# A graph layer with a routed FFN: visits planned from each window's first node, search products in two parts, expert rows added in the output

### Which function is being tuned?

```python
def gnn(h, W, att, src, dst):                 # h = layernorm(x)
    z = einsum('nd,hdf->nhf', h, W)
    es, ed = z . att[:, :F], z . att[:, F:]
    e = leaky_relu(es[src] + ed[dst], 0.01);  e = where(e == 0, -1000, e)
    alpha = softmax of e over the edges of one dst
    return segment_sum(alpha[..., None] * z[src], dst)
def ffn(x):                                   # x = layernorm(x)
    top_p, top_idx = top_k(softmax(x @ Wr + br), 2);  weights = top_p / top_p.sum()
    xn = layernorm(x, no affine);  xe = xn * ln_g[e] + ln_b[e]
    y = gelu(xe @ W1[e] + b1[e]) @ W2[e] + b2[e]          # for every expert e
    return sum over the two chosen of weights * y
x = x + gnn(layernorm(x), W, att, src, dst)
x = x + ffn(layernorm(x))
```

### What does the change do?

The search gets a column group 0 ahead of the 49: the first node of each of the 128-node windows. The products come in two parts (groups 0 to 21, then 22 to 49), each followed by its own `find_tiles`; the fetches of a part wait for that part. From group 0 alone `count_first` and one product with `ones` give all windows' starts, and `plan_visits` (the former planning code, moved) runs ahead of the counts of the other groups. `route` stores x in the output in place of `x2d`, the last window's 106 rows in two transfers; `experts` adds to the output with a bounds check (rows at or past 6250 are dropped), and the copy at the end is gone.

```diff
+    NC = NT + 1
+    PARTS = ((0, 22), (22, NC))
...
-            def find_tiles():
+            def find_tiles(part):
+                at = slice(*PARTS[part])
+                n = at.stop - at.start
+                dve.wait_ge(runs_found, part + 1)
+                found = sps[1 + part][:, 0:n * (RT + 1)].rearrange("p (w k) -> p w k", k=RT + 1)
...
+                K["tiles_at"].append(s.n)
+            def count_first():
+                dve.wait_ge(first_row_in, 16)
+                by_look(dve.tensor_tensor(less[:, 0, :], rowsI[:, 0, :], nodeF[:, 0:1].to_broadcast([P, P]), ALU.is_lt))
+                by_look(dve.tensor_reduce(first_at[:, :], less[:, 0, :], AX.X, ALU.add))
+                by_look(dve.scalar_tensor_tensor(out=first_at[:, :], in0=tile_of[:, 0:1], scalar=float(P), in1=first_at[:, :],
+                                                 op0=ALU.mult, op1=ALU.add))
+                by_look(dve.tensor_scalar(first_diag[:, :], K["ident"][:, 0:NT], first_at[:, 0:1], None, ALU.mult))
+                K["first_at"] = s.n
+            def plan_visits():
+                dve.wait_ge(spread, 1)
+                dve.tensor_copy(start[:, 0:NT], sps[3][:, 0:NT]).then_inc(look, s.one())
...
-            for c in range(3):
-                statistics(c)
+            statistics(0)
+            find_tiles(0)
+            statistics(1)
+            statistics(2)
             moments(0)
             normalize(0)
-            find_tiles()
+            count_first()
+            find_tiles(1)
             statistics(3)
             statistics(4)
             normalize(1)
...
             normalize(2)
+            plan_visits()
             count_edges(0)
+            count_edges(1)
             normalize(3)
-            count_edges(1)
+            count_edges(2)
             normalize(4)
-            count_edges(2)
             count_edges(3)
...
             pool.wait_ge(ids_out, 32)
-            pool.wait_ge(look, K["tiles_at"])
-            for w in range(NT):
-                pool.indirect_dma_start(
-                    out=rowsI[:, w, :], out_offset=None, in_=ids.rearrange("k (t e) -> (k t) e", e=P),
...
+            for part in range(2):
+                pool.wait_ge(look, K["tiles_at"][part])
+                for n in range(*PARTS[part]):
+                    landed = rows_in[(n - 1) // C] if n else first_row_in
+                    pool.indirect_dma_start(
...
             pool.wait_ge(planned, 1)
...
-            for w in range(NT):
-                mm = pe.matmul(sps[1][:, w * (RT + 1):(w + 1) * (RT + 1)], over[0:RUNS, w * P:(w + 1) * P], steps_up[:, :], start=True, stop=True)
-            mm.then_inc(runs_found, 1)
+            for part, (c0, c1) in enumerate(PARTS):
+                for n in range(c0, c1):
...
+                mm.then_inc(runs_found, 1)
...
+            chunk(0)
+            pe.wait_ge(look, K["first_at"])
+            pe.matmul(sps[3][:, 0:NT], K["ones"][:, :], first_diag[:, :], start=True, stop=True).then_inc(spread, 1)
+            with pe.Fori(1, NT // C) as c:
+                chunk(c)
...
-            pe.matmul(sps[2][:, 0:NT], from_first[:, :], at_node[:, :], start=True, stop=True).then_inc(spread, 1)
...
             for c in range(NT // C):
                 sp.wait_ge(x2_ready, c + 1)
-                sp.dma_start(K["x2d"][c * C * P:(c + 1) * C * P, :].rearrange("(t p) d -> p t d", p=P),
-                             X[:, c * C:(c + 1) * C, :]).then_inc(x2_out, 16)
+                full = min(C, NT - 1 - c * C)
+                sp.dma_start(out[c * C * P:(c * C + full) * P, :].rearrange("(t p) d -> p t d", p=P),
+                             X[:, c * C:c * C + full, :]).then_inc(x2_out, 16)
...
+            for p0, p1 in ((0, TAIL // 16 * 16), (TAIL // 16 * 16, TAIL)):
+                sp.dma_start(out[(NT - 1) * P + p0:(NT - 1) * P + p1, :], X[p0:p1, NT - 1, :]).then_inc(x2_out, 16)
...
             sp.wait_ge(y_added, 16 * T * ETL)
-            for c in range(OUT):
-                at = slice(c * NODES // OUT, (c + 1) * NODES // OUT)
-                sp.dma_start(out[at, :], K["x2d"][at, :]).then_inc(out_stored, 16)
-            sp.wait_ge(out_stored, 16 * OUT)
...
                     pool.indirect_dma_start(
-                        out=K["x2d"][:, :], out_offset=bass.IndirectOffsetOnAxis(ap=K["dest"][:, T * n + t:T * n + t + 1], axis=0),
-                        in_=y[:, n % B, t, :], in_offset=None, compute_op=ALU.add).then_inc(y_added, 16)
+                        out=out[:, :], out_offset=bass.IndirectOffsetOnAxis(ap=K["dest"][:, T * n + t:T * n + t + 1], axis=0),
+                        in_=y[:, n % B, t, :], in_offset=None, bounds_check=NODES - 1, oob_is_err=False,
+                        compute_op=ALU.add).then_inc(y_added, 16)
```

More of the change, by code:

```diff
@@ L123, in nodes_and_plan @@
         X = K["x2"]
-        K["moments_at"] = []
+        K["moments_at"], K["tiles_at"] = [], []
         wz = sb("wz", [P, KD, D + 2 * HEADS])
@@ L138, in nodes_and_plan @@
         srcI = sb("srcI", [RUNS, RE], I32)
-        nodeI = sb("nodeI", [P, NT], I32)
-        nodeF = sb("nodeF", [P, NT])
+        nodeI = sb("nodeI", [P, NC], I32)
+        nodeF = sb("nodeF", [P, NC])
         below = sb("below", [P, P])
@@ L143, in nodes_and_plan @@
         corner = sb("corner", [P, P])
-        from_first = sb("from_first", [P, P])
+        first_at = sb("first_at", [P, 1])
+        first_diag = sb("first_diag", [P, NT])
         heads = sb("run_heads", [RUNS, RT])
@@ L148, in nodes_and_plan @@
         steps_up = sb("steps_up", [RUNS, RT + 1])
-        lessT = sb("lessT", [P, NT, RT])
-        tile_of = sb("tile_of", [P, NT])
-        tile_ix = sb("tile_ix", [P, NT], I32)
+        lessT = sb("lessT", [P, NC, RT])
+        tile_of = sb("tile_of", [P, NC])
+        tile_ix = sb("tile_ix", [P, NC], I32)
         at_node = sb("at_node", [P, NT])
@@ L180, in nodes_and_plan @@
         marks = sb("marks", [P, 2, VB])
-        numberI = sb("numberI", [P, NT * P], I32)
-        over = sb("over", [P, NT * P])
+        numberI = sb("numberI", [P, NC * P], I32)
+        over = sb("over", [P, NC * P])
         rowsI = numberI[:, :].rearrange("p (w e) -> p w e", e=P)
@@ L210, in nodes_and_plan @@
         runs_found = sem("runs_found")
+        first_row_in = sem("first_row_in")
         rows_in = [sem(f"tile_rows_in{c}") for c in range(NT // C)]
         spread = sem("starts_spread")
+        next_up = sem("next_starts")
         step = sem("plan_step")
@@ L245, in _ @@
             by_look(dve.tensor_scalar(bound[:, :], bound[:, :], -1.0, None, ALU.add))
-            dve.wait_ge(made, 1)
+            dve.wait_ge(made, 2)
             dve.tensor_scalar(over[0:RUNS, :], numberI[0:RUNS, :], bound[:, 0:1], None, ALU.is_gt).then_inc(look, s.one())
@@ L251, in _ @@
             K["steps_at"] = s.n
+            dve.wait_ge(made, 4)
+            by_look(dve.tensor_copy(nodeF[:, :], nodeI[:, :]))
             dve.wait_ge(w_in, 16 * (KD + 1))
@@ L291, in normalize @@
                                       ALU.subtract, ALU.mult).then_inc(xn_ready, 1)
-            def find_tiles():
[L295 to L301, removed]
-                                                 op0=ALU.mult, op1=ALU.add))
-                by_look(dve.tensor_scalar(tile_of[:, :], tile_of[:, :], -1.0, 0.0, ALU.add, ALU.max))
-                by_look(dve.tensor_scalar(tile_ix[:, :], tile_of[:, :], float(ETILES), None, ALU.add))
-                K["tiles_at"] = s.n
+            def find_tiles(part):
[3 more added lines that the diff above has]
+                found = sps[1 + part][:, 0:n * (RT + 1)].rearrange("p (w k) -> p w k", k=RT + 1)
+                by_look(dve.tensor_tensor(lessT[:, at, :], found[:, :, 0:RT], nodeF[:, at].unsqueeze(2).to_broadcast([P, n, RT]), ALU.is_lt))
+                by_look(dve.tensor_reduce(tile_of[:, at], lessT[:, at, :], AX.X, ALU.add))
+                by_look(dve.scalar_tensor_tensor(out=tile_of[:, at], in0=found[:, :, RT], scalar=float(RT), in1=tile_of[:, at],
+                                                 op0=ALU.mult, op1=ALU.add))
+                by_look(dve.tensor_scalar(tile_of[:, at], tile_of[:, at], -1.0, 0.0, ALU.add, ALU.max))
+                by_look(dve.tensor_scalar(tile_ix[:, at], tile_of[:, at], float(ETILES), None, ALU.add))
+                K["tiles_at"].append(s.n)
@@ new lines, in _, with by_visit @@
+            plan = Tally()
+            def by_visit(ins):
+                ins.then_inc(step, plan.one())
+                dve.wait_ge(step, plan.n)
+            def plan_visits():
+                dve.wait_ge(spread, 1)
+                dve.tensor_copy(start[:, 0:NT], sps[3][:, 0:NT]).then_inc(look, s.one())
+                by_look(dve.memset(start[:, NT:NT + 1], float(EDGES)))
+                dve.wait_ge(made, 6)
+                dve.tensor_copy(v[:, :], vI[:, :]).then_inc(step, plan.one())
+                by_visit(dve.tensor_copy(startI[:, 0, :], start[:, :]))
```

(108 more changed lines are left out.)

### What did one profiled run look like?

How to read it: one execution, slowest core, us unless ns; L and a number is a source line. 1 busy time by engine, 2 the same in 40 slices (tenths; PEclk the granted TensorE clock), 3 DMA queues, 4 the chain that set the end, 5 groups by cost and what they waited for, 6 DMA issues and landing times. The chain is left out here.

```text
span 2141.5 us, 38466 instructions
## 1 busy us (share of the span) xinstructions
PE 1506.3 (70%) x8404; PEld 1106.1 (52%) x8405; DVE 1338.3 (62%) x3341; ACT 1041.4 (49%) x3606; POOL 1264.7 (59%) x1206
## 2 busy tenths in 40 slices
PE   7700166666667666666666564747999999999994
PEld 6600033444344344444343342225888888888883
DVE  7421656766676676777666669764666666666662
ACT  2400067667757766768566554622333333333331
POOL 5676777777777777777777733201445544544552
PEclk9955567777776766787777777855999999999997
DMA  6411456555555655644444421546233232223235
GB/s 235 141 35 61 140 151 177 160 153 168 170 151 155 181 152 153 175 117 112 109 113 111 109 57 55 169 110 262 41 49 49 47 47 47 47 48 49 49 49 139
DMA packets 144461, 243.37 MB, mean 114 GB/s; under 512 B 34379, under 2 KB 105109, under 8 KB 141766
## 3 DMA queue, kind: packets, MB, share of 16 engines
q0 software_dynamic: 65216, 145.06, 28.9%
q1 hardware_dynamic: 79142, 97.37, 13.6%
HBM read 185.95 MB, written 62.78 MB: 116 GB/s over the span
## 5 line engine op out<-in xcount | busy, mean ns | idle before, releaser
L954 POOL DMA_INDIRECT z<-zt,srcV x832 | 800.9, 963 | 263.8 <-issue 185.6
L1047 PE MATMUL ups<-z,hot 128*128 128x260 f32 x1664 | 631.2, 531 | 205.7 <-ACT z L972 145.9
L972 ACT ACTIVATE z<-z 128x64 f32<-128x64 f32 x2496 | 606.6, 333 | 5.3 <-ACT z L984 4.9
L1047 PEld LDWEIGHTS ups<-z,hot 128*128 128x128 f32 x1664 | 394.5, 259 | 404.9 <-DVE acc L851 230.0
L851 DVE TENSOR_TENSOR acc<-ups,acc 128x260 f32 x832 | 349.2, 420 | 236.9 <-PE ups L1047 218.4
L1578 POOL DMA_INDIRECT x2d<-y,dest x112 | 193.3, 1726 | 298.2 <-ACT y L1678 281.1
L1613 PE MATMUL hps<-exT,w 128*128 128x256 f16 x2736 | 310.1, 274 | 6.8 <-issue 5.5
L1624 PE MATMUL yps<-w,hparts 128*128 x2688 | 302.6, 273 | 0.0
L1613 PEld LDWEIGHTS hps<-exT,w 128*128 x2736 | 267.1, 98 | 43.0 <-issue 11.0
L1624 PEld LDWEIGHTS yps<-w,hparts 128*128 128x128 f16 x2688 | 263.0, 98 | 29.8
L1666 ACT ACTIVATE h<-hps,b1T 128x256 f32<-128x256 f32 x456 | 185.0, 472 | 61.5 <-PE hps L1613 45.7
(11 more groups left out here) (319 smaller groups left out, 1506.4 us busy)
## 6 DMA issues: line engine op xcount, KB each, us to landing
wraw<-in_L_ffn_W_dram SPq DMA_DIRECT2D x64, 256.0 KB, 4.2
wsplit<-wparts SPq DMA_DIRECT2D x64, 256.0 KB, 3.0
w<-wsplit SPq DMA_DIRECT2D x16, 1024.0 KB, 22.8
z<-zt,srcV POOLq DMA_INDIRECT x832
x2d<-x SPq DMA_DIRECT2D x7, 896.0 KB, 6.4
xnd<-xnorm SPq DMA_DIRECT2D x7, 896.0 KB, 4.7
out_dram<-x2d SPq DMA_DIRECT2D x5, 1250.0 KB, 13.3
x<-in_x_dram SPq DMA_DIRECT2D x6, 896.0 KB, 10.1
```

The costliest lines, as they stand in the source:

```text
L954: pool.indirect_dma_start(out=z[:, g % 2, j, :], out_offset=None, in_=zt[:, :], in_offset=bass.IndirectOffsetOnAxis(ap=K["srcV"][:, n:n + ...
L972: ins = act.activation(part, part, ACT.Copy, scale=z[:, h, j, D + hd:D + hd + 1])
L1047: pe.matmul(ups[j % NB][:, 0:ZW], hot[:, (j // HB) % 2, j % HB, :], z[:, h, j, :], start=True, stop=True).then_inc(multiplied, 1)
```

### How long did it take before?

| what | us |
|---|---|
| median of 3 runs (lowest to highest) | 2144.62 (2144.54 to 2147.72) |
| the profiled execution's own time | 2143.21 |
| its span in the trace | 2141.5 |
| GpSimd busy / span | 1264.7 (59%) |
| VectorE busy / span | 1338.3 (62%) |
| TensorE matmul busy / span | 1506.3 (70%) |

### What was expected?

GpSimd's indirect transfers were taken to pace the first 205 us, and a result copy the end. The start's 13 us (2.7 + 11.9 - 1.3) and the end's 22 us make 35 us: predicted 2109 us, range 2102 to 2116.

### What happened to the run time?

Change in run time: -1.5%.

The changed kernel takes 2112.43 us (median of 4 runs, 2112.06 to 2113.99) against 2144.58 us before: a ratio of 0.9853, 95% interval 0.9841 to 0.9865. It is faster by 32 us at the medians, or 1.5%. The profiled execution, the slowest of the four, took 2113.99 us, with a span of 2112.2 us.

A forecast was written before the change was run, and what follows sets the result against it.

The forecast's parts named there:

- The end, predicted at 22 us: After the last add: rows added in the output, no copy; kernel ends near 2119 us instead of 2141.5 us, 22 us.
- The start, predicted at about 13 us: First 205 us, paced by GpSimd's indirect transfers: 2.7 + 11.9 - 1.3, about 13 us saved.
- the fetches began 2.4 us earlier: Start of the row fetches: 2.5 to 3 us earlier, held by the edge-number store landing near 34 us; 2.7 in the sum.
- the gap shrank by 11.9 us: Ahead of the visit fetches: visits planned from the first row alone, so the 12 us gap shrinks to 0.3 us.
- one more fetch: Row fetches, 50 in place of 49: the added fetch costs 1.3 us.
- The limit on the early search: Row fetches read edge numbers whose second store lands near 34 us, so they begin 2.5 to 3 us earlier, not 11.
- About 25 us: Two-part search: with 22 of 50 column groups in the first part, the first indices would be there at this time.
- The later projection: VectorE plans about 6 us between chunks; projection ends some 8 us later, about 107 us, before the scatters at about 115 us.
- The rival, adds with a bounds check at 5 us each: Adds into the output: 5 us instead of 1.56, 13.2 us a pair against TensorE's 11.3, about 2215 us; chance of slower 0.03.

### Why was the prediction right, and which term was off?

- **Main cause.** Two waits are gone, and that is the 32 us. The copy of the whole result behind the last add was worth 22.1 us: the span ends 2.7 us after the last add in place of 24.8 us, and the change of the end alone (results added in the output, no copy) took the kernel from 2144.4 to 2122.93 us. The start brings the other 10 us: GpSimd no longer stands idle for 12 us between the 49 row fetches and the 14 visit fetches, because the visits are planned from each window's first node while the fetches still run; with the plan moved back behind the last count and all else kept the gap came back (10.64 us) and the kernel took 2119.61 us in place of 2112.43.
- **The end, predicted at 22 us: right.** The step said that the kernel would end when the last add lands, and that the stores ahead of the experts would only change their destination. Both held: the span ends 2.7 us after the last add, and the change of the end alone gave 21.5 us at the medians.
- **The start, predicted at about 13 us: too large by 3 us.** The first gather of the aggregation came 10.1 us earlier. Three terms of the sum held: the fetches began 2.4 us earlier (2.7 predicted), the gap shrank by 11.9 us, one more fetch costs 1.3 us. The mis-sized term is the one more fetch as the only cost of the row fetches: together they took 4.05 us more, not 1.3. With the plan ahead of the counts VectorE no longer waits for the rows, so its compares fall into the middle of fetches, and a fetch begun during a compare of two tensors ends only 0.82 to 0.83 us after the compare: 1.81 us in place of 0.95 in the worst case of this kernel. With the plan behind the counts two fetches were held in place of six. The Trainium skill, "GPSIMD Engine Reference", section "8. Key points", says that GpSimd shares its SBUF interfaces with VectorE and contends with VectorE instructions that have two SBUF inputs; the trace agrees, with 1.69 us for a fetch begun during a compare of two tensors and 0.95 us for one begun during a sum over one tensor of the same size.
- **The limit on the early search: right.** The prediction said that two parts of the search would not bring 11 us at the start of the fetches, because the stores of the edge numbers, which the fetches read, land near 34 us. The fetches did start at 34.55 us, released by that store. With the stores issued ahead of six of the seven loads of x they started at 24.61 us, and the kernel took 2105.52 us. The first part of the indices is thus ready some 7 us before it can be used: at 27.2 us in the changed kernel. About 25 us had been predicted; the products began 3.2 us later than before, which the prediction did not foresee and which by luck the late stores hide.
- **What two parts are worth depends on what they are compared with.** Against the kernel before, the fetches began 2.4 us earlier, as predicted. Against the changed kernel with its search in one part it is 6 us: there the fetches started at 40.53 us. Some 3 us of these come from a compare of VectorE that takes 3 us longer in both kernels than in the kernel before and so delays the products; in two parts the late stores hide it. At the first gather 3.6 us of the 6 are left. The kernel with one part took 2116.54 us, but its runs spread from 2112.23 to 2118.1 us, so the 4 us at the medians are not clear of noise.
- **The later projection: harmless, as predicted.** The last projection products end at about 104 us, 8.6 us later than before (107 us predicted). The scatters follow the visit fetches at 0.30 us, so neither the places of the nodes nor the projection is waited for.
- **The rival, adds with a bounds check at 5 us each that would make GpSimd the bottleneck: did not come.** They take 2.08 us in the mean instead of 1.73; the last two take 1.57 and 1.56 us, as before. GpSimd has 243 us of idle time ahead of the adds, so hardly any of it shows: from the first of the experts' fetches to the last add the profiled executions took 640.2 us before and 640.8 us after, and the change of the end alone gave 21.5 of 22.1 us.
- **Open.** From the first gather of the aggregation to the last add, the profiled executions took 1911.1 us before and 1911.8 us with the end alone changed, but 1913.0 to 1914.5 us in the four with the new start. In the changed kernel 1.9 of its 3 us lie between the last gather and the first of the experts' fetches (219.6 against 217.7 us). One execution of each is too little to say whether 1 to 3 us of the start's gain are given back there.

### What carries over to other kernels?

A long chain of indirect transfers is shortened by asking which few results the next batch of addresses needs, fetching these first and computing the addresses behind the rest. Before a search is made faster, read in the trace what else its consumer waits for: here a small store behind large loads held it. With that store issued ahead of most of the loads the kernel took 2105.52 us, 6.9 us less at the medians, though about a third of the gain at the fetches came from a shorter compare of VectorE and not from the store. Results that are only copied at the end should be accumulated where they belong. And work moved into the shadow of GpSimd's transfers is not free if it reads two tensors on VectorE at the same time.

### What did the runs show of the hardware that was not expected?

VectorE's compare of all numbers with a bound, one tensor as input, took 3.54 us for 6272 elements before and 6.63 us for 6400 elements after. It is no matter of size: with the stores of the edge numbers issued ahead of most loads of x the same 6400 elements took 3.64 us. The timelines, first before, then after the change, then with the stores moved ahead:

```profile
9.38 3.54 DVE L247 TENSOR_SCALAR over<-numberI,bound 112x6272 f32<-112x6272 int32 x1
9.59 3.48 POOL L487 TENSOR_SCALAR_AFFINE_SELECT from_first<-from_first 128x128 f32<-128x128 f32 x1
...
13.02 3.08 POOL L489 MEMSET clear<- 128x3584 f32 x1
```

```profile
9.48 0.29 POOL L514 TENSOR_SCALAR_AFFINE_SELECT corner<-corner 128x128 f32<-128x128 f32 x1
9.51 6.63 DVE L253 TENSOR_SCALAR over<-numberI,bound 112x6400 f32<-112x6400 int32 x1
9.71 3.08 POOL L516 MEMSET clear<- 128x3584 f32 x1
```

```profile
8.99 3.64 DVE L253 TENSOR_SCALAR over<-numberI,bound 112x6400 f32<-112x6400 int32 x1
9.23 3.54 POOL L515 TENSOR_SCALAR_AFFINE_SELECT above<-above 128x128 f32<-128x128 f32 x1
```

The two engines do not run together here: one waits for the other. Before, GpSimd's select was held (3.48 us where such a select takes 0.29) until the compare had ended. After, that select is gone, and GpSimd's 3.08 us fill of a tile came next; the compare ended 3.35 us after the fill (9.71 + 3.08 = 12.79, 9.51 + 6.63 = 16.14), about its own undisturbed length. With the stores moved ahead the compare began 0.5 us earlier, met another select, and that select was held again (3.54 us).

The order of the starts does not tell who waits: in each of the three the compare had begun 0.20 to 0.24 us before the instruction of GpSimd, and the select waited for it while the fill did not. Whether it is the kind of instruction that decides (the select reads a tile and writes one, the fill only writes) or something that the rows do not show is open. What the traces give is that the compare was slow in the three kernels where the fill came next, and undisturbed in the three where a select did. So the likely reading is that the deletion of one select, on an engine that had nothing urgent to do, delayed the search by 3 us, through what then stood next in GpSimd's queue. In the changed kernel the late stores hide that; with the search in one part it is paid. The Trainium skill ("GPSIMD Engine Reference", "8. Key points") names VectorE's two-port modes as the other case of this contention; no row shows in which mode the compare ran. A run with the fill moved behind the compare and nothing else changed was not made.
